# Making GpSimd's residual addition wait until VectorE has formed the activation scales and their square

**Profiler page.** The page is one execution under the profiler, slowest core; times in us unless marked ns, Lnnn a source line. Parts: engine busy times, 40 slices in busy tenths (PEclk is TensorE's granted clock), DMA queues, the critical chain, the costliest instruction groups (busy, mean ns, idle before and its releaser), DMA issues.

```text
span 1432.6 us, 37419 instructions
## 1 busy us (share of the span) xinstructions
PE 1277.3 (89%) x12850; PEld 566.9 (40%) x12850; DVE 1229.8 (86%) x2744; ACT 1137.9 (79%) x1225; POOL 926.8 (65%) x1438
## 2 busy tenths in 40 slices
PE   5889999999999999999999999999999999999852
PEld 3333444444334344434444443444344343444331
DVE  7658999998999898998998999989989989898654
ACT  1788888887888887888888888888878888888921
POOL 5135766766676667676666776756676766666557
PEclk9799999999999999999999999999999999999975
DMA  5464565655655564664556466555646645556320
GB/s 181 147 189 150 164 196 182 201 175 163 208 165 166 165 201 141 201 196 141 180 184 196 154 195 208 159 164 172 199 139 207 193 139 183 183 159 196 106 62 31
DMA packets 174560, 241.39 MB, mean 168 GB/s; under 512 B 28464, under 2 KB 145200, under 8 KB 174512
## 3 DMA queue, kind: packets, MB, share of 16 engines
q1 hardware_dynamic: 140176, 206.68, 45.4%
q10 hardware_dynamic: 34336, 34.08, 7.5%
HBM read 154.70 MB, written 69.21 MB: 156 GB/s over the span
## 4 chain that ended last, share of the span: by engine, by line
PE 48%; DVE 27%; issue 12%; ACT 7%; POOL 2%; SPq 1%; DMA 1%; DVEq 0%; ACTq 0%; POOLq 0%
PE heads_ps L762 17%; PE scores_ps L749 10%; DVE diagonal L1349 9%; PE misc_ps L678 7%; ACT probs L967 4%; PE misc_ps L634 4%; DVE weighted L1257 3%; DVE ln_stats L1190 3%; DVE v_sb L1234 3%; PE misc_ps L605 2%; DVE xscale L1313 2%; DVE heads L1246 2%; DVE absmax L1307 2%; PE misc_ps L720 1%; PE misc_ps L711 1%
## 5 line engine op out<-in xcount | busy, mean ns | idle before, releaser
L967 ACT ACTIVATE probs<-scores_ps 128x1024 f32<-128x1024 f32 x768 | 765.8, 1024 | 181.6 <-PE scores_ps L749 180.8
L762 PE MATMUL heads_ps<-probs,v_sb 128*32 128x512 f32 x4096 | 525.5, 608 | 4.3 <-DVE heads L1246 2.4
L1349 DVE TENSOR_TENSOR diagonal<-scores_ps,comp 128x1024 f32<-128x1024 f32 x256 | 312.3, 1220 | 109.6 <-PE scores_ps L749 109.3
L749 PE MATMUL scores_ps<-q_rep,k_rep 64*128 64x128 f16 (+2 forms) x5120 | 327.2, 252 | 63.0 <-DVE diagonal L1349 51.0
L749 PEld LDWEIGHTS scores_ps<-q_rep,k_rep 64*128 64x128 f16 x5120 | 162.5, 95 | 355.9 <-DVE diagonal L1349 150.1
L974 ACT ACTIVATE probs<-diagonal 128x2048 f32<-128x2048 f32 x128 | 245.5, 1918 | 0.0
L1065 POOL TENSOR_TENSOR ln_neg_mean<-zero,ln_moments 128x4 f32<-128x4 f32 (+1 forms) x98 | 19.9, 203 | 242.5 <-DVE ln_moments L1198 242.4
L762 PEld LDWEIGHTS heads_ps<-probs,v_sb 128*32 128x32 f32 x4096 | 95.5, 109 | 171.5 <-issue 169.6
L1111 POOL TENSOR_TENSOR q_hl<-weighted,q_hl 128x768 f16<-128x768 f32 x64 | 105.9, 1654 | 64.9 <-DVE q_hl L1264 64.9
L1257 DVE SCALAR_TENSOR_TENSOR weighted<-misc_ps,edges 128x384 f32<-128x384 f32 x256 | 127.8, 541 | 7.0 <-PE misc_ps L634 5.4
L678 PE MATMUL misc_ps<-wo,heads_c 128*128 128x256 f32 x504 | 124.8, 391 | 0.0
(11 more groups left out here) (155 smaller groups left out, 1708.5 us busy)
## 6 DMA issues: line engine op xcount, KB each, us to landing
q_rep<-q_scratch SPq DMA_DIRECT2D x128, 384.0 KB, 4.0
k_rep<-k_scratch SPq DMA_DIRECT2D x256, 192.0 KB, 4.5
q_scratch<-q_hl SPq DMA_DIRECT2D x64, 384.0 KB, 2.4
k_scratch<-k_hl SPq DMA_DIRECT2D x64, 384.0 KB, 3.4
x_in<-in_L_attn_x_dram ACTq DMA_DIRECT2D x32, 512.0 KB, 4.3
heads_c<-heads SPq DMA_DIRECT2D x256, 64.0 KB, 3.3
den_spread<-den_scratch SPq DMA_DIRECT2D x256, 64.0 KB, 2.3
x_res<-in_L_attn_x_dram ACTq DMA_DIRECT2D x32, 512.0 KB, 6.1
```

Of the source, the lines that this page charges most:

```text
L749: ins = mm(scores_ps[:, place + par, at:at + n * P], k_rep[rows, pair, kv_, k_cols], q_rep[rows, pair, qv_, q_cols], start=True, stop=True)
L762: ins = mm(heads_ps[W32 * g:W32 * (g + 1), :], v_sb[:, b.slot, kt, at:at + W32], probs[:, quad % 2, g, kt, :], start=(kt == 0), stop=(kt = ...
L967: nc.scalar.activation(flat[:, :, at:at + S], scores_ps[:, place:place + 2, :], ACT.Exp, scale=EXP_SCALE).then_inc(off_probs, 1)
L1349: v.tensor_tensor(diagonal[:, quad % 2, 2 * two:2 * two + 2, :], scores_ps[:, place:place + 2, :], comp[:].rearrange("p t n -> p (t n)").u ...
```

**Timings so far.**

| | before |
|---|---|
| median of 3 runs | 1443.37 us (1438.68 to 1443.58) |
| profiled execution, its own time | 1434.7 us |
| its span | 1432.6 us |
| TensorE matmul busy | 1277.3 us (89%) |
| VectorE busy | 1229.8 us (86%) |
| ScalarE busy | 1137.9 us (79%) |
| GpSimd busy | 926.8 us (65%) |

**Task.**

```python
x = x + _layernorm(attn(_layernorm(x)))                 # 16 heads, latent K/V, decay mask, softmax
x = x + _layernorm(ffn(_layernorm(x)))

def ffn(x, weight):
    xh = x @ H                                          # Hadamard
    scale = clip(max(abs(xh), axis=-1), 1e-5) / 7       # activation scale, one for each token
    xq = clip(round(xh / scale), -8, 7) * scale
    return einsum('bsi,oi->bso', xq, ternary(weight))
```

**Patch.**

`add_out` takes a flag. In the pipeline's iterations it is set, and then the addition of `x1` waits for `square_ready` of the following batch, which VectorE signals with the square of the scales in the same iteration. The normalization into `out_sb` ahead of the addition does not wait. What lies behind the addition in GpSimd's order (`heads_c`, the split of k, and so on) moves with it. The batches that are finished after the pipeline do not have the wait.

```diff
-            def add_out(b):
+            def add_out(b, scales_first=False):
                 m = ln[4]
                 pool.wait_ge(ln_ready[4], b.done)
...
                 ins.then_inc(ffn_normed, 1)
                 pool.wait_ge(ffn_normed, b.done)
+                if scales_first:
+                    pool.wait_ge(square_ready, b.other(1).done)
                 nc.gpsimd.tensor_tensor(out_sb[:, b.rows], out_sb[:, b.rows], x1[:, b.slot, b.rows], ALU.add).then_inc(out_ready, 1)
...
-                        steps[name](b.other(DISTANCE_OF[group]), *part)
+                        steps[name](b.other(DISTANCE_OF[group]), *part, **({"scales_first": True} if name == "add_out" else {}))
```

**Forecast.** The prediction took VectorE to hold up TensorE around the change. Of 2.9 us freed on VectorE per batch, an average 1.5 us would reach TensorE in 29 of 32 batches, about 44 us, giving 1399 us (1375 to 1426).

**Effect.** The kernel now needs 5.0% less time.

| | before | after |
|---|---|---|
| median | 1442.19 us (1438.68 to 1443.58, 4 runs) | 1368.64 us (1367.56 to 1371.17, 4 runs) |
| span of the profiled execution | 1432.6 us | 1366.3 us |
| TensorE matmul busy | 1277.3 us (89%) | 1258.9 us (92%) |
| VectorE busy | 1229.8 us (86%) | 1184.8 us (87%) |
| ScalarE busy | 1137.9 us (79%) | 1135.7 us (83%) |

The ratio is 0.9496 (95% interval 0.9473 to 0.9519): 73.6 us faster. The two profiled executions (1434.7 and 1368.28 us) lie only 66.4 us apart, because the one of before ran faster than the four runs of its median. Two added lines of code shift the numbers: the square is now line 1319 (before 1317), `xscale` 1315 (1313), the diagonal block 1351 (1349), the quantization 1323 (1321) and the addition 1131 (1129).

What follows compares the result with a forecast made beforehand.

Steps and rivals of the forecast that it cites:

- each small instruction sits out one long GpSimd instruction: Ahead of the diagonal block, VectorE's two four-element instructions wait for GpSimd's addition and heads_c, taking 1.01 and 2.18 us.
- 2.13 us of TensorE's time are lost in the batch looked at: Before the scores, TensorE waits 2.13 us for VectorE's diagonal block, with nothing else to do.
- The step that failed: TensorE's wait for the diagonal block: 2.13 us, lowered to an average 1.5 us over 29 batches, saves about 44 us.
- What is added: GpSimd's addition starts about 1.9 us later; VectorE's quantization may wait up to about a microsecond for heads_c.
- the feared case: VectorE's quantization sits out heads_c and split of k, 4.0 us; the next diagonal block pays: 1475 us, slower chance 0.04.

**Why the direction was right and the size too small.**

The kernel became 73.6 us faster (1442.19 to 1368.64 us), the forecast was 44 us faster (1399 us, 1375 to 1426), so the time lies below the range.

**The main cause, shown.** In 22 of 27 batches of the kernel before, VectorE's square of four elements a partition stood behind GpSimd's `heads_c` and took 2.18 us instead of 0.13 us; `xscale` ahead of it stood behind GpSimd's addition and took 0.84 to 1.02 us instead of 0.17 us. The diagonal block behind them in VectorE's order was late, and TensorE waited 1.95 to 2.14 us for it. With only the square moved elsewhere in VectorE's order, and GpSimd as early as before, the kernel took 1388.89 us. With the scales protected but 2.7 us of other VectorE work put ahead of the diagonal block it took 1444.10 us, no better than before. So it is VectorE's time ahead of that block that was won, and the later GpSimd is only the means.

**That each small instruction sits out one long GpSimd instruction: right.** Where the addition waited for the maxima alone (1412.68 us), it started at 710.97, the square at 711.16, and they ended at 713.34 and 713.37; in the kernel after, where the square comes first, it takes 0.13 us. The page "SBUF — State Buffer" of the Trainium skill, section "Who interferes with whom", has a rule for this: a VectorE instruction with two SBUF inputs contends with a GpSimd instruction that reads SBUF, and the one that comes second waits for the whole of the other. By that rule the order decides, and not the size, and the trace agrees: 2.21 us for 4 elements a partition. The square is such an instruction; `xscale` has one input, and that it was held is read from its end, which falls within 0.03 us of the addition's in each of the 27 batches of the kernel before.

**That 2.13 us of TensorE's time are lost in the batch looked at: right.** In the kernel after the score matmuls there start without a wait for the diagonal block.

**The step that failed: a microsecond of TensorE's idleness was counted as a microsecond of time, and what the held instructions cost beyond it was put at nothing.** The forecast lowered 2.13 us to 1.5 us for the average batch and took that, 29 times, as the whole gain, 44 us. The idleness itself was about that: 45.6 us in the 27 batches, 1.69 us each. That the two lie so close is luck. I had taken off almost a third because in other batches ScalarE or a matmul would end the wait first, but in all 22 batches in which the square was held TensorE waited for the diagonal block. The other 5 had no wait because the square came ahead of `heads_c` or together with it and was not held. These 27 batches became 66.0 us shorter, 20.4 us more than the idleness, for two reasons:

- The granted clock. In 8 of the 22 batches it fell from 2.4 to 1.2 GHz behind the wait, and the next 14 matmuls took 4.16 us instead of 2.53 us. The periods put it at 1.63 us a batch, 13.0 us in all. With 2.7 us of statistics instructions in the square's stead the clock fell in 8 batches as well; with 1.31 to 1.33 us of idleness in each batch, or none, it fell in none of the 27. That the wait brings it on is shown by these runs; why it took 8 batches and not the others is open.
- ScalarE's path. The wait of `xscale` also delays the reciprocal that ScalarE's rounding needs, and through ScalarE's exponentials the scores. With the square out of the way and `xscale` still held, a batch took 40.16 us against 39.46 us after: 0.70 us. The sum had counted this wait, 0.88 us, only as VectorE's time. In the kernel before it cost 0.65 us in each of the 5 batches without the long wait. In the other 22 batches 0.14 to 0.21 us each remain beside idleness and clock, and no run shows what they are. Together that is the remaining 7.4 us.

By the periods a batch gained 0.65 us (5 of them), 2.26 us (14) or 3.89 us (8), 2.44 us in the mean. Even 2.13 us for each of 29 batches, which the forecast named as the most, gives 62 us and was too low. Some 7 us of the 73.6 us are in no trace: the profiled execution of before took 1434.7 us, the median of its runs 1442.19 us. In 13 later runs of that kernel the mean granted clock was 0.966 in the fastest (1433.32 us) and 0.961 in the slowest (1451.15 us); what else differs between runs is open. The instructions' own times were off by little: `xscale` was to take 0.13 us and takes 0.17 us.

**What is added: right.** GpSimd's addition, which now waits for the square, was to start about 1.9 us later. Counted from the start of VectorE's maxima (690.89 us, before 721.19 us) it starts 1.89 us after it instead of 0.07 us ahead of it, 1.96 us later. The quantization was to wait up to about a microsecond for `heads_c`: it takes 1.58 us instead of 0.69 us, 0.89 us more. The next diagonal block starts at 697.98, as its scores are made (697.46, 0.62 us), and TensorE does not wait behind it. The quantization gets in between `heads_c` and the split of k, which is then the one that is held (2.12 us instead of 1.65 us). So the feared case, a quantization that sits out both of them for 4.0 us, does not arise.

**What to carry to other kernels.**

When an instruction on a few elements lasts many times its minimum and ends together with an instruction of another engine, suspect that it is held: look at what stands behind it in its engine's order, for that pays. Compare the minimum with the median of the same instruction, order the two engines so that the short one goes first, and let the long one wait on a semaphore if it has time to spare. When the price of such a wait is summed, look at many batches one by one, and count what the wait of TensorE does to the matmuls behind it.

**What was not expected of the hardware.**

- A TensorE that idled 1.85 to 2.14 us amid dense work lost half its clock in some batches: in 8 of the 22 with 1.95 to 2.14 us of idleness, in 8 of the first 28 with the 2.7 us of statistics ahead of the block, in none of 27 with 1.31 to 1.33 us. The mean granted clock over 5 us behind one such wait (2.14 us) was 0.66, with the next matmuls slowed from 1.47 to 2.33 us.
- The reciprocal of the same four elements was not held: where the addition waited for the maxima alone it started at 711.06, inside the addition (710.97 to 713.34), and took 0.18 us, as in the kernels before and after. Eight statistics instructions with one SBUF input took 2.70 us (from 600.46 us on) beside the addition (600.69 to 603.07), 0.34 us each. Of VectorE's instructions looked at here only `xscale`, the square and the quantization were held.
